# A macaron transformer block on one core: output projection by token tiles, both expert FFNs begun with two of four batches

### What is the reference?

```
x = x + 0.5 * ffn(layernorm(x))          # x: 4 batches x 512 tokens x 128
x = x + attention(layernorm(x))
x = x + 0.5 * ffn(layernorm(x))

attention: q, k, v = x @ Wq, x @ Wk, x @ Wv   (16 heads of 64)
  over key blocks of 64:  o = (alpha * o + exp(s - m_new) @ v) / l_new    # divided at each block
  return heads @ Wo
ffn: probs = softmax(x @ router_w)      # 8 experts, the best 2 of a token count
  routed = sum over experts of combine * (silu(x @ w1[e]) @ w2[e])
  shared = sigmoid(x @ shared_gate_w) * ((silu(gate) * up) @ shared_down)
  return routed + shared
```

### Which lines change?

The output projection takes the tokens as rows: for each of a batch's four token tiles it sums eight products straight into the layout of x, with the tile of the heads as weights, so that the copy by ScalarE and the turning back go. The first token tile of batch 0 is projected inside the last pair of heads. Router and norm are done for batches 0 and 1 before the experts of either FFN; those of batches 2 and 3 lie among the experts of batches 0 and 1, the router's exponential among the SiLUs of batch 1. The first FFN's constants for the attention are prepared later on GpSimd, the split of its weights is in two parts, and the projections q, k, v of the second pair of heads lie among the experts of batch 3 instead of in the first steps of the attention. The norm of batch 3 for the attention (its steps called `aside`) and its turning move into the first pairs of heads.

```diff
-            return psM[:, :] if norm == 1 else psA[:, b, :]
+            return psM[:, :] if norm == 1 or b >= 2 else psA[:, b, :]
+
+
+        z_banks = (psM, psB[0], psY, psB[1])
+
+        def logit_bank(b):
+            return psA[:, 2 + b, :] if b < 2 else psM[:, :]
...
-            nc.scalar.activation(w1_hi[:, :], w_raw, ACT.Copy).then_inc(split_s, 1)
-            normed(0, 2, 1)
-            turned(0, 0)
+            for part in w1_parts:
+                nc.scalar.activation(w1_hi[:, part], w_raw[:, part], ACT.Copy).then_inc(split_s, 1)
+                if part.start == 0:
+                    turned(0, 0)
             turned(0, 1)
-            normed(0, 3, 1)
-            logits(0, 0)
-            turned(0, 2)
-            logits(0, 1)
-            turned(0, 3)
-            logits(0, 2)
-            logits(0, 3)
-            router_exps(0)
+            for b in range(2):
+                logits(0, b)
+            router_exps(0, 0, 2)
             for e in range(NE):
                 silu(0, 0, e)
+                if e == 5:
+                    normed(0, 2, 2)
+                if e == 7:
+                    turned(0, 2)
+                    normed(0, 3, 2)
             for e in range(NE):
                 silu(0, 1, e)
+                if e == 0:
+                    turned(0, 3)
+                if e in (2, 3):
+                    logits(0, e)
+                if e == 5:
+                    router_exps(1, 2, B)
                 if e == 7:
-                    normed(1, 0, 2)
+                    normed(1, 0, 3)
...
+            pair_of_units(-1, 2, "v")
...
+            for b in range(2):
+                turned(2, b)
+                logits(1, b)
             act.wait_ge(bsum_s, 2 * UNITS)
-            for b in range(B):
-                if b in (0, B - 1):
-                    turned(2, B - 2 + b // (B - 1))
-                logits(1, b)
-            router_exps(1)
+            router_exps(2, 0, 2)
             for e in range(NE):
                 silu(1, 0, e)
-            with act.Fori(1, B) as b:
+                if e == 5:
+                    normed(2, 2, 9)
+                if e == 7:
+                    turned(2, 2)
+                    normed(2, 3, 9)
+            for e in range(NE):
+                silu(1, 1, e)
+                if e == 0:
+                    turned(2, 3)
+                if e in (2, 3):
+                    logits(1, e)
+                if e == 5:
+                    router_exps(3, 2, B)
+            with act.Fori(2, B) as b:
                 for e in range(NE):
...
+            for b in range(2):
                 stats_of(0, b, x_in_s[b], 16)
-            scales(0, 0, B)
-            normed(0, 0, 1)
-            normed(0, 1, 1)
-            dve.wait_ge(split_s, 2)
-            for part in (slice(0, 4 * F), slice(4 * F, NH * F)):
+            scales(0, 0, 2)
+            for b in range(2):
+                normed(0, b, 1)
+            for n, part in enumerate(w1_parts):
+                dve.wait_ge(split_s, 2 + n)
                 V.tensor_tensor(w1_lo[:, part], w_raw[:, part], raw(w1_hi[:, part]), ALU.subtract)\
                  .then_inc(w1_lo_s, 1)
-                if part.start == 0:
+                if n == 0:
                     lo(0, 0)
-            for b in range(1, B):
-                lo(0, b)
-            dve.wait_ge(consts_s, NU)
-            router(0)
-            first_experts(0)
+                    lo(0, 1)
+            dve.wait_ge(first_s, 1)
+            router(0, 0, 2)
+            for b in range(2, B):
+                stats_of(0, b, x_in_s[b], 16)
+
+            def scales_of(norm, first, end):
+                return lambda k: scale_step(k, norm, first, end) if k < 14 else None
+
+            for e in range(NE):
+                if e == NE - FFN_LAG - 1:
+                    lo(0, 2)
+                    gate(0, 0)
+                add(0, 0, e, scales_of(0, 2, B))
+            lo(0, 3)
...
+            attended(0)
+            scales(2, 0, 1)
+            normed(2, 0, 7)
+            attended(1)
+            scales(2, 1, 2)
+            lo(2, 0)
+            normed(2, 1, 8)
+            attended(2)
+            lo(2, 1)
+            router(2, 0, 2)
+            attended(3)
+
+            for e in range(NE):
+                if e == NE - FFN_LAG - 1:
+                    lo(2, 2)
+                    gate(1, 0)
+                add(1, 0, e, scales_of(2, 2, B))
+            lo(2, 3)
+
+            def router_2_3(k):
+                if QT * 5 <= k < QT * 5 + 13:
+                    router_step(k - QT * 5, 3, 2, B)
+
+            for e in range(NE):
+                if e == 4:
+                    router_start(3, 2, B)
+                if e == NE - FFN_LAG - 1:
...
+            def out_projection(b, t):
+
+                if t == 0:
+                    pe.wait_ge(o_s, UNITS // 2 if b >= 2 else PAIRS * (b + 1))
+                for h in range(PAIRS):
+                    at = (b * PAIRS + h) * S + t * P
+                    ins = T.matmul(z_banks[b][:, t * D:(t + 1) * D], oT[:, at:at + P],
+                                   wo[:, h * D:(h + 1) * D], start=(h == 0), stop=(h == PAIRS - 1))
+                if t == QT - 1:
+                    ins.then_inc(z_ps, 1)
...
+                if here(i, s, TURNS - 1, 2):
+
+
+                    scoresT(0, 0)
+                    pe.wait_ge(v_s, 2 * TURNS)
+                    out_projection(0, 0)
+                    scoresT(0, 1)
+                    add_c(0, 0)
+                    add_c(0, 1)
+                    scoresT(0, 2)
+                    add_c(0, 2)
+                    scoresT(0, 3)
+                    add_c(0, 3)
+                    last_products()
...
-            turn_x(0, 0)
-            for b in range(B):
-                if b + 1 < B:
-                    turn_x(0, b + 1)
-                if b == 0:
-                    pe.wait_ge(router_s, 1)
+            for b in range(2):
+                turn_x(0, b)
+            pe.wait_ge(router_s, 1)
+            for b in range(2):
                 logits(0, b)
-            pe.wait_ge(w1_lo_s, 2)
+            pe.wait_ge(w1_lo_s, 1)
             hidden(0, 0, 0)
-            turn_logits(0)
+            turn_logits(0, 0, 2)
             for j in range(1, HEAD_START):
                 hidden(0, 0, j)
+            pe.wait_ge(w1_lo_s, 2)
             pe.wait_ge(w2_in_s, 16 * 2)
             for e in range(NE):
                 expert(0, 0, e, HEAD_START)
+                if e == 7:
+                    turn_x(0, 2)
             for e in range(NE):
                 expert(0, 1, e)
+                if e == 0:
+                    pe.wait_ge(xT_lo_s, 3)
+                    turn_x(0, 3)
...
                 expert(0, 3, e)
+                if e == 0:
+                    pe.wait_ge(v_s, 1)
+                    turn_x(1, 1)
+                if e == 3:
+                    pe.wait_ge(xT_lo_s, B + 2)
+                    pair_of_units(-1, 2, "q")
+                if e == 5:
+                    pair_of_units(-1, 2, "k")
+                if e == 7:
+                    pair_of_units(-1, 2, "v")
...
 
-            def turn_back(b):
-                pe.wait_ge(zT_s, b + 1)
-                if b >= 2:
-                    pe.wait_ge(z_s, b - 1)
-                for t in range(QT):
-                    ins = T.transpose(psB[b % 2][:, t * P:(t + 1) * P], pT[:, b, t * P:(t + 1) * P],
-                                      ident[:, :])
-                ins.then_inc(z_ps, 1)
-
-
-            for b in range(B):
-                pe.wait_ge(o_s, PAIRS * (b + 1))
-                for h in range(PAIRS):
-                    ins = T.matmul(psA[:, b, :], wo[:, h * D:(h + 1) * D],
-                                   oT[:, (b * PAIRS + h) * S:(b * PAIRS + h + 1) * S],
-                                   start=(h == 0), stop=(h == PAIRS - 1))
-
-                    if h == 0 and b >= 2:
-                        turn_x(2, b - 2)
-                    if h == 1 and b >= 1:
-                        turn_back(b - 1)
-                ins.then_inc(zT_ps, 1)
-            turn_back(B - 1)
-            turn_x(2, B - 2)
-            for b in range(B):
-                if b == B - 1:
-                    for j in range(B - 1):
-                        hidden(1, 0, j)
-                    turn_x(2, B - 1)
-                logits(1, b)
-            turn_logits(1)
-            for j in range(B - 1, HEAD_START):
+            for t in range(1, QT):
+                out_projection(0, t)
+            for t in range(QT):
+                out_projection(1, t)
+            turn_x(2, 0)
+            out_projection(2, 0)
+            out_projection(2, 1)
+            logits(1, 0)
+            out_projection(2, 2)
+            out_projection(2, 3)
+            turn_x(2, 1)
+            out_projection(3, 0)
+            out_projection(3, 1)
+            logits(1, 1)
+            out_projection(3, 2)
+            turn_logits(1, 0, 2)
+            out_projection(3, 3)
+            pe.wait_ge(silu_s, NE * B)
```

(198 more changed lines are left out.)

100 lines of the change are left out of this document (41 added, 59 removed).

### Where does the old version spend its time?

How to read it: one execution, slowest core, us unless ns; L and a number is a source line. 1 busy time by engine, 2 the same in 40 slices (tenths; PEclk the granted TensorE clock), 3 DMA queues, 4 the chain that set the end, 5 groups by cost and what they waited for, 6 DMA issues and landing times.

```text
span 683.6 us, 12457 instructions
## 1 busy us (share of the span) xinstructions
PE 634.5 (93%) x2920; PEld 417.1 (61%) x2920; DVE 529.3 (77%) x1496; ACT 518.8 (76%) x1088; POOL 181.2 (27%) x158
## 2 busy tenths in 40 slices
PE   1899967699999999999999999999999989978997
PEld 0688855455656566565666566565665533447996
DVE  5598778488888888888888888888888860677776
ACT  3534356599999999999999999999999983124332
POOL 4130012133334332333324333243323420000000
PEclk9999997899999999999999999999999999998999
DMA  7122416365768657576575765857668510000001
GB/s 213 45 96 121 108 24 170 100 169 135 209 148 217 165 145 208 149 208 169 146 211 149 200 169 148 221 147 191 178 148 223 144 44 0 0 1 0 17 15 31
DMA packets 82502, 88.57 MB, mean 130 GB/s; under 512 B 8496, under 2 KB 53552, under 8 KB 82352
## 3 DMA queue, kind: packets, MB, share of 16 engines
q1 hardware_dynamic: 79824, 87.06, 47.9%
q10 hardware_dynamic: 2656, 1.25, 0.7%
HBM read 16.98 MB, written 4.19 MB: 31 GB/s over the span
## 4 chain that ended last, share of the span: by engine, by line
PE 75%; ACT 4%; DVE 3%; issue 1%; DMA 1%; SPq 0%; DVEq 0%; ACTq 0%
PE psY L1115 16%; PE psB L1150 10%; PE psA L1134 9%; PE psB L1159 9%; PE psA L1139 8%; PE psM L1050 3%; PE psM L1051 3%; PE psA L1314 3%; PE psM L1052 3%; PE psB L1097 3%; PE psY L1097 2%; PE psA L1052 1%; PE psA L1050 1%; PE psA L1051 1%; ACT pT L466 1%
## 5 line engine op out<-in xcount | busy, mean ns | idle before, releaser
L371 POOL TENSOR_TENSOR half<-e_sb 128x512 f32<-128x512 f32 x128 | 163.1, 1284 | 350.0 <-DVE dd L849 190.9
L829 DVE TENSOR_REDUCE bmax<-psA 128x16 f32<-128x1024 f32 x128 | 155.1, 1212 | 39.7 <-PE psA L1139 36.2
L455 ACT ACTIVATE e_sb<-psA,dd 128x512 f32<-128x512 f32 x256 | 162.5, 691 | 10.1 <-DVE dd L833 8.9
L466 ACT ACTIVATE pT<-psB 128x512 f32<-128x512 f32 x256 | 147.5, 608 | 5.7 <-PE psB L1159 4.9
L1115 PE MATMUL psY<-pT,v_st 128*64 128x512 f32 x512 | 125.4, 612 | 0.0
L1150 PE MATMUL psB<-q_hh,k_hl 128*128 128x512 f32 x256 | 100.1, 431 | 5.9 <-ACT pT L466 5.9
L438 ACT ACTIVATE e_sb<-psA 128x512 f32<-128x512 f32 x72 | 42.6, 597 | 70.9 <-PE psA L1052 69.2
L821 DVE TENSOR_REDUCE bsum<-half 128x16 f32<-128x512 f32 x128 | 84.6, 681 | 4.5 <-POOL half L371 4.2
L1134 PE MATMUL psA<-k_hl,q_hh 128*128 128x512 f32 x256 | 84.6, 412 | 3.4 <-ACT e_sb L455 2.0
L1159 PE MATMUL psB<-q_lc,k_hb 81*128 81x512 f32 x256 | 84.1, 410 | 0.8 <-ACT q_lc L516 0.8
L516 ACT ACTIVATE q_lc<-oT 17x128 fp32r<-17x128 f32 x256 | 78.7, 307 | 4.0 <-DVE oT L890 0.2
(11 more groups left out here) (135 smaller groups left out, 857.7 us busy)
## 6 DMA issues: line engine op xcount, KB each, us to landing
q_hh<-qk_pair SPq DMA_DIRECT2D x128, 128.0 KB, 2.4
k_hl<-qk_pair SPq DMA_DIRECT2D x128, 128.0 KB, 2.4
q_lc<-qk_pair SPq DMA_DIRECT2D x64, 128.0 KB, 2.4
k_hb<-qk_pair SPq DMA_DIRECT2D x64, 128.0 KB, 2.4
w<-w_split SPq DMA_DIRECT2D x32, 256.0 KB, 2.9
v_st<-v_next SPq DMA_DIRECT2D x32, 256.0 KB, 2.7
wv<-w_split SPq DMA_DIRECT2D x16, 256.0 KB, 3.0
xs_hi<-xT_hi SPq DMA_DIRECT2D x15, 256.0 KB, 2.7
```

Of the source, the lines that this page charges most:

```text
L371: pool.tensor_tensor(half[:, g, :, :], ev[:, :, 0:BLK // 2], ev[:, :, BLK // 2:BLK], ALU.add).then_inc(half_s, 1)
L455: ins = nc.scalar.activation(e_sb[:, g, (q % 2) * S:(q % 2 + 1) * S], psA[:, q, :], ACT.Exp, bias=dd[:, k % 2, q, NBLK - 1:])
L466: nc.scalar.activation(pTs[u_k][:, k, :], psB[k % 2][:, :], ACT.Exp)\
L829: step(V.tensor_reduce(bmax_n[:, g * 2 * NBLK:(g + 1) * 2 * NBLK], psA[:, 2 * g:2 * g + 2, :].rearrange("p t (j k) -> p (t j) k", k=BLK), ...
```

### How fast was the old version?

| what | us |
|---|---|
| median of 3 runs | 687.57 (687.44 to 688.56) |
| the profiled execution / its span | 685.37 / 683.6 |
| PE busy (share of the span) | 634.5 (93%) |
| DVE busy | 529.3 (77%) |
| ACT busy | 518.8 (76%) |
| POOL busy | 181.2 (27%) |

### Did it help?

The edit saved 2.5% of the run time.

The changed kernel takes 670.59 us (median of 4 runs, 668.94 to 674.57) against 688.07 us: a ratio of 0.975, 95% interval 0.9703 to 0.9797, so 14 to 20 us less. The profiled execution took 670.48 us with a span of 668.7 us. The profiled one of before, 685.37 us, was on the fast side of its runs, so the two traces show 14.9 us of the 17.5.

The account below looks back on a forecast made before the run. Serial waits between engines bound both FFN starts and the attention's start, TensorE the middle of the FFNs; gains of 7.5, 4 and some 6 us, together 17.5 to 18.5, gave 669.5 us, range 661 to 678.

Parts of the forecast that it names:

- The tail: From output projection to second FFN's second products: gap of 46.7 us cut to an estimated 34; net gain 7.5 us.
- The first FFN: Its start: second products from about 20.5 us instead of 30.07, with less norm and router work ahead; net 4 us.
- the same 5.5 us: Payback among the experts: two turnings, two logits, late router about 3.5 us; two more table loads, 2 us of stall.
- The attention's start: First steps of the attention: projections hidden among the experts save some 6 us of waits, net of their own products.
- The way to slower: Both FFNs: VectorE's added norms and router steps plus table loads cost two batches 6 us each, ending at 690; slower 0.03.

### Why was the prediction right, and which terms were off?

**The main cause.** Before the change the engines waited in a row for norms and router between two stages; the change puts these beside other work. Two places carry nearly all of the 14.9 us that the traces show, one profiled execution of each kernel. The first is the tail, from the attention's last output (ScalarE's last copy of a pair of heads) to the end: 109.8 us became 102.6, 7.2 us less. Norms and logits of batches 0 and 1 now run while TensorE projects batches 2 and 3, and their router steps run beside the last tile and the hidden layers. With norm and router of all four batches put back ahead of the second FFN's experts, the rest of the change kept, the kernel took 684.05 us and the tail 112.6. The second place lies ahead of the attention's first output, 142.7 us became 136.3, 6.4 us less: with the old start of the attention put back alone, the kernel took 680.35 us and its first output came at 142.67 us, where it was in the kernel before. The remaining 1.3 us are loop and last pairs.

How much of this was waiting, the windows up to the first output, over 28 intervals of the loop, over the last 3 and over the tail say (from:to, length, PE busy, granted clock, DMA share, GB/s). Before:

```profile
0.00:142.67 142.67, 109.56 (x600) 0.94 0.37 107
142.67:538.98 396.31, 395.66 (x1682) 1.00 0.68 176
538.98:573.79 34.81, 30.01 (x110) 0.95 0.25 65
573.79:683.64 109.85, 99.29 (x532) 0.96 0.04 10
```

After:

```profile
0.00:136.28 136.28, 108.77 (x600) 0.95 0.39 113
136.28:532.05 395.77, 395.56 (x1681) 1.00 0.68 176
532.05:566.13 34.08, 30.24 (x127) 1.00 0.26 67
566.13:668.75 102.62, 94.51 (x692) 1.00 0.04 11
```

Ahead of the first output TensorE's idle time fell by 5.6 us and its busy time by 0.8. In the tail it was the other way round: idle time fell by some 2.5 us (10.6 to 8.1), busy time by 4.8.

**The tail** was forecast at 7.5 us net: the gap from the first product of the output projection to the experts' first second product was to shrink from 46.7 us to 34, with 5.5 us paid back among the experts (by these terms 7.2). The gap became 35.1, 4.4 us came back, net 7.2. That the token layout does not make the projection's products cheaper was right: four token tiles take 7.16 us, so all 16 take 28.6, where 28 was reckoned for the old layout. And alone it saved nothing: with token tiles but all four batches ahead of the experts the tail took 112.6 us, and with the old layout and four batches 111.4. There, what the layout takes from TensorE (97.5 us busy against 100.8) comes back as waits (15.1 us idle against 10.6). With two batches first these waits are gone, and the same saving can count: the 16 turnings back, 0.67 us for each four, and the tile of 1.8 us that moved into the last pair are part of the 4.8 us. So the two-batch start is worth 10.0 us on top of the token layout; what it would be worth with the old layout no run shows.

**The first FFN** was forecast at 4 us net, and here the sizing failed. The start was right: second products at 21.19 us where 20.5 was said. What failed is the term "the same 5.5 us" paid back: batches 0 and 1 (from gate to gate, VectorE's product near the end of each batch's experts) became 3.6 and 3.8 us longer, 7.3 in all. In batch 0 TensorE's products grew by 0.9 us and its idle time by 2.6: it fills its three banks and waits 1.38 us for VectorE, which takes the statistics of batches 2 and 3 before its first addition, and it waits 0.86 and 0.42 us for SiLUs, which ScalarE does behind the norms of these batches (1.6 us each). VectorE's timeline:

```profile
22.82 1.64 DVE L682 BATCH_NORM_STATS2 stats<-x 128x6 f32<-128x128 f32 x8 [0.19 <-DVE rt L801]
24.38 0.34 DVE L827 SCALAR_TENSOR_TENSOR x<-psY,rt,x 128x128 f32<-128x128 f32 x1
```

Batch 1 pays the turning and the logits moved into it, by which TensorE's busy time grew by 2.8 us, and the exponential with its two table loads, which cost 0.7 us there and 1.2 us in the second FFN (gate to gate, against a kernel with a copy in the exponential's place). Of the 8.9 us, 1.3 are left at the gate of batch 2. With the first FFN put back alone, GpSimd's order included, the kernel took 673.55 us and its first output came only 0.5 us later.

**The attention's start** was forecast at "some 6 us", from waits of 2.21 and 2.00 us before single products near 100 us. The size was right: 6.4 us with the old start put back alone. The waits were in part others, and so this term owes something to luck. The wait of 2.21 us went with the moved projections, but that of 2.00 us became one of 3.86; the largest that went is the one for the norm of batch 3 (4.46 us), later than the stretch that was read (TensorE's timeline before):

```profile
129.02 1.08 PE L1057 MATMUL psM<-ident,xn 128*128 128x128 f32 x4 [4.46 <-ACT xn L421]
131.51 1.22 PE L1134 MATMUL psA<-k_hl,q_hh 128*128 128x512 f32 x2 [1.41 <-DVE xT_lo L691]
```

The projections moved among the experts of batch 3 make that batch 4 us longer (19.3 us from gate to gate, 15.3 before), and from its gate to the first output 43.6 us pass instead of 52.7: net 5.1, and 6.4 at the first output together with the 1.3 us by which the first FFN is ahead. Put back singly, the two parts give 0.5 and 6.4 us, a little more than the whole.

**The way to slower**, VectorE and the table loads holding back two batches of each FFN by 6 us each, came in part: the batches became 3.6 and 3.8 us longer in the first FFN, 0.7 and 3.8 in the second, and about half of that is TensorE's own products. VectorE can hold the experts back more by another way, GpSimd: with the first FFN begun with four batches, but GpSimd's splits and constants left late, batch 1 took 17.7 us instead of 14.8 and the kernel 676.94 us, 3.4 us more than with GpSimd's old order. In the changed kernel the same collisions are mild (steps of 0.15 us stretched to 0.4 to 1.2), and no wait of TensorE's products in batch 1 is put down to VectorE.

**The total** of 18 us (its terms add up to 17.5) came out at 17.5, partly by luck: the first FFN gave 0.5 to 1.3 us instead of 4; loop and last pairs, of which nothing was forecast, gave 1.3, and the runs' medians differ by 2.6 us more than the traced executions do.

**The clock**, a term that the forecast did not have, is part of the gain. All runs of the changed kernel had a mean granted clock of 0.981 to 0.992, the runs of the kernel before 0.966 to 0.980. In the two traces a span of 683.6 us at 0.978 lacks 15.0 us of full clock (what the mean is short of 1.00, times the length) and one of 668.7 us at 0.990 lacks 6.7; so at most some 8 of the 14.9 us pass through the clock (an estimate; some of it fell while TensorE was idle). In the tail it goes with the order: between the projection and the second products the three executions with four batches ahead of the experts had a granted clock of 0.88, 0.82 and 0.75 and began the second products at half clock (2.05 to 2.08 us a group); the five with two batches had 1.00 there (1.16 us a group in the changed kernel). In the last pairs it also changes where the code does not (below). No run holds the clock fixed, so its share was not isolated.

### What carries over to other kernels?

Between two stages, begin the next with the part of the batch that is ready while the last stage's products of the rest still run; look for the gap in which one engine's chain (norm, turning, router) has nothing beside it, and count with it the clock of the products behind it. Price what moves into a busy stage by the engine that does it, not by TensorE's products alone: statistics ahead of the first addition, table switches and another engine's long subtractions each showed up as a wait. Work taken from an engine counts only where that engine is not waiting: leaving out the turning back saved nothing in a tail that waited for norms. When parts of a change are put back one by one, compare the traces by marks: a stretch whose code was the same took 1.7 to 4.6 us longer in the traces of the experiments than in that of the changed kernel.

### What did the hardware show beyond that?

**The clock in the last pair of heads.** The last interval between outputs took 6.1 us in the changed kernel's traced execution and up to 9.1 us in experiments with the same code there. In windows over it (from:to, length, PE busy, granted clock, DMA share, GB/s) the changed kernel has

```profile
560.00:566.10 6.10, 5.56 (x23) 1.00 0.00 0
```

and the one with the old attention's start

```profile
569.70:578.70 9.00, 8.55 (x23) 0.62 0.00 0
```

In both, TensorE goes through like short waits for ScalarE before it and in it (0.4 to 0.8 us each), so these alone do not decide; a clock of 0.62 is a mean of full speed, 2.4 GHz, and half of it, 1.2 GHz. The last 3 intervals ranged from 34.1 to 38.7 us over the profiled executions of the six kernels with this code. The clock is enough to account for it: one of the two longest has 16.2 us at 0.89 and 9.0 us at 0.62 there, which lack 5.2 us of full clock (an estimate), and is 4.6 us longer than the shortest, which has 1.00. The Trainium skill, "TensorE: Matmul & The Clock Gate", section "What's actually happening", has it that the clock is gated down by default, that activity releases it, and that the same kernel can differ in this from run to run; the runs agree, with mean granted clocks of 0.981 (674.57 us) to 0.992 (668.94 us) over four runs of the changed kernel.

**GpSimd and VectorE.** The step of 0.15 us that lasted 2.26 us ended with GpSimd's subtraction. The Trainium skill, "SBUF — State Buffer", section "Who interferes with whom", says that a VectorE instruction with two inputs in SBUF contends with a GpSimd instruction that reads SBUF, that the shared ports are an exclusive lock, and that the order of issue decides which of the two is blocked. The case above (two inputs in rs, begun at 46.51 us, against a read of oT begun at 46.39) agrees with it, at 2.26 against 0.15 us.
